# A first attention duo whose maxima are added on TensorE by broadcast weights, with a reordered head

## Chip, cores and metric

The kernel runs on all 8 cores of one Trainium2 chip. Each core takes 4 of the 32 batch rows and there is no traffic between cores. The metric is the device time of the slowest core in microseconds.

## What is computed

One layer of gated cross attention and one gated mixture-of-experts block, in fp32. Cut to what matters:

```python
x = x + tanh(g_xattn) * xattn(layernorm(x), ctx)
x = x + tanh(g_ffn) * moe(layernorm(x))

def xattn(x, context):           # x: (32, 64, 256), 8 heads of 64
    q, k, v = Wq @ x, Wk @ context, Wv @ context
    sim = einsum('bhdi,bhdj->bhij', q, k)      # 256 x 256 for each head
    attn = softmax(sim, axis=-1)
    out = einsum('bhij,bhdj->bhid', attn, v)
    return Wout @ transposed(out) + bout
```

The kernel multiplies the weights first: Wk with Wq gives one 64x64 matrix per head (`mf`), Wv with Wout another (`nf`). So the "keys" of a head are `mf` times the context, and the scores are those keys times the normed x. Scores are held transposed (key position j on partitions, query position i in columns), so the maximum over j, which is subtracted for each i, has to be brought into columns before it can be added.

## The kernel before

**Names.** A core's 4 batch rows b have 8 heads each; a *half* m is 4 heads (8 halves), a *duo* d is 2 heads (16 duos). TensorE works through a list of products, the ring. Each product owns a pair of PSUM banks; of the ring's three pairs one is handed on when its last reader is done. G m are the keys of half m; S s the plain scores of duo s, made only for their maxima; P d the exact scores of duo d, in three products (`duo_products`) and a fourth that adds the maxima; M m the maxima of half m turned into rows; V b the values of batch row b; w d (`weighted`) the sums of values weighted with the exponentials of duo d. `pa_banks` is a fourth pair, which holds the sums of w, and at the start the product of the value weights and V 0.

**What the other engines do.** ScalarE copies the key weights out of PSUM (`key_weights`), the high part of the keys (`keys_high`, kh), the value weights (`value_weights`, nf), the turned maxima (`max_in`, mx), the values (`values_out`, u) and takes the exponentials (`expo`, ex). VectorE takes the low part of the keys (`keys_low`, kl) and the maxima (`maxima`, nmax). GpSimd does the low parts of x and context and the identity (`ident_r`). Every queue's order is written out by hand.

**The head, in TensorE's order:** 18 products on zeros, both key projections, 3 products on zeros, G 0, 4 products on zeros, S 0, S 1, G 1, the value projections, the first duo's own turning of maxima (`first_max_rows`), the products of P 0 and its added maxima, V 0, M 0, S 2, P 1, S 3, G 2, w 0, M 1, the products of P 2, S 4, P 2, then the turns, which begin with S 5 and w 1.

The products on zeros compute nothing. Their number stands in `BUSY`.

The head of ScalarE's queue:

```python
act.dma_start(xc_s[:, 0, 0, :], xc[:, 0, 0, :]).then_inc(x0_in, 16)
act.dma_start(xc_s[:, 0, 1, :], xc[:, 0, 1, :]).then_inc(c0_in, 16)
key_weights(0)
key_weights(1)
keys_high(0)
```

One load of ScalarE's function table is put into the program by the compiler, directly ahead of the first activation, which is that of `key_weights(0)`.

Of the kernel before, what the change touches and what calls it, by code (L numbers as in the profile page):

```python
# [9 lines left out]
ALU = mybir.AluOpType  # L10
# [25 lines left out]
BUSY = {"start": 18, "products": 3, "keys": 4, "tokens": 1}  # L36
# [31 lines left out]


def uses_in(n):  # L70
# [7 lines left out]
    else:  # L78
# [6 lines left out]
HEAD = {("G", 0): 0, ("S", 0): 1, ("S", 1): 2, ("G", 1): 0, ("P", 0): 1, ("M", 0): 2, ("S", 2): 0, ("P", 1): 1, ("S", 3): 2,  # L85
        ("G", 2): 0, ("M", 1): 1, ("S", 4): 1, ("P", 2): 2}
# [36 lines left out]
def build(nc, wqk, wvo, small, xc, xres, w_all, out):  # L123
    with ExitStack() as stack:
# [42 lines left out]
        nmax_first = sb("nmax_first", [P, JB, P], F32R)  # L167
        mx_first = sb("mx_first", [P, N], F32R)
# [65 lines left out]
        mprod = ring_banks[:, 2, :, 0:HEADS // 4 * C].rearrange("p i (k c) -> p i k c", c=C)  # L234
        nprod = pa_banks[:, :, 0:HEADS // 2 * C].rearrange("p o (k c) -> p o k c", c=C)

        wvo_in, small_in, x0_in, c0_in, xc1_in, xc_in, xr_in = (sem(f"{n}_in") for n in ("wvo", "small", "x0", "c0", "xc1", "xc", "xr"))
# [14 lines left out]
        first_values = sem("first_values")  # L252
# [18 lines left out]
        first_maxima = sem("first_maxima")  # L271
        first_in = sem("first_in")
# [49 lines left out]
        def ring_of(use, i):  # L322

            return ring_banks[:, PAIR_OF[RING_AT[use, i]], :, :]
# [46 lines left out]
        first_rows = ring_banks[0:MAX_ROWS, 0, :, N:N + JB * C]  # L371

        ZEROS = 3 + 2
# [5 lines left out]
        def _(sp):  # L379
# [4 lines left out]
            sp.dma_start(kst[:, :], small).then_inc(small_in, 16)  # L384
# [16 lines left out]
        def _(pe):  # L401
# [38 lines left out]
            def keys(banks, m):  # L440
# [4 lines left out]
                if b == 0:  # L445
                    pe.wait_ge(mf_done, i + 1)
                    pe.wait_ge(c0_in, 16)
                    for p in range(2):
                        rows = rows_of(p)
                        heads = mf[rows, 2 * i:2 * i + 2, :].rearrange("r k c -> r (k c)")  # L450
                        mm = pe.matmul(banks[:, p, 0:N], heads, xc_s[rows, 0, 1, :], start=True, stop=True)  # L451
# [12 lines left out]
            def values(banks, b):  # L464

                pe.wait_ge(nh_done, 1)
# [10 lines left out]
            def values_at_once():  # L477

                pe.wait_ge(nf_done, 1)
                for jb in range(JB):  # L480
                    rows = rows_of(jb)
                    mm = pe.matmul(pa[jb], xc_s[rows, 0, 1, P * jb:P * jb + P], nf[rows, :, :].rearrange("r h c -> r (h c)"), start=True, stop=True)
                mm.then_inc(first_values, 1)

            def hi_scores(banks, s):
# [3 lines left out]
                if s == 0:  # L489
                    keep_busy(BUSY["keys"], banks)  # L490
# [11 lines left out]
            def turned_maxima(out, of):  # L502
                for ib in range(JB):
                    for s in range(2):
                        rows = rows_of(s)
                        mm = pe.matmul(out[:, s, C * ib:C * ib + C], of[rows, ib, 0:MAX_ROWS], ident_r[rows, C * s:C * s + C], start=True, stop=True)  # L506
                return mm

            def max_rows(banks, m):

                pe.wait_ge(max_done, 2 * (m + 1))
                return turned_maxima(banks[0:MAX_ROWS, :, 0:JB * C], nmax[m % 2])
# [22 lines left out]
            def duo_scores(banks, d):  # L535

                m, p = divmod(d, 2)
                if d not in (0, 2):
                    duo_products(banks, d)
                if d == 0:  # L540
                    pe.wait_ge(sel_done, SEL)
                    pe.wait_ge(first_in, 1)
                else:
                    pe.wait_ge(mi_done, m + 1)
                rows_in = mx_first if d == 0 else mx[m % 2]
                for g in range(2):
                    rows = rows_of(g)
                    mm = pe.matmul(banks[:, g, :].rearrange("j (b i) -> j b i", i=N), sel[rows, p, :],  # L548
                                   rows_in[rows, :].unsqueeze(1).broadcast_to([C, JB, N]), start=False, stop=True)
                return mm  # L550

            def weighted(d):
# [199 lines left out]
        def _(act):  # L752
# [14 lines left out]
            def keys_high(m):  # L767
# [4 lines left out]
                act.activation(kh[m % 3][:, :, :], ring_of("G", m)[:, :, 0:N], ACT.Copy).then_inc(kh_done, 1)  # L772

            def max_in(m):
# [4 lines left out]
                if m < 2:  # L779
                    act.wait_ge(mz_done, m + 2)  # L780
# [3 lines left out]
            def first_max_in():  # L784
                act.wait_ge(first_maxima, 1)
                act.wait_ge(mz_done, 1)
                act.activation(mx_first[0:MAX_ROWS, :].rearrange("r (b s i) -> r b s i", s=2, i=C),
# [563 lines left out]
```

## Time and profile before

| what | value |
|---|---|
| median of 3 runs | 86.92 us (86.79 to 89.5) |
| the profiled execution's own time | 86.77 us |
| its span on the slowest core (core 3) | 85.0 us |
| spans of the 8 cores | 83.9 to 85.0 us |
| TensorE busy, share of the span | 93% |
| VectorE, ScalarE, GpSimd busy | 72%, 59%, 57% |

The span runs from the first to the last instruction of a core in one profiled execution; the time holds 1.77 us more that lie around it. Times in the rows count from the start of a core's span. A busy TensorE is not TensorE at its peak: ends of its products are modelled and products overlap.

### The profile page before, as it was taken

To read this page: it belongs to the slowest core of one execution; us is meant where nothing else is said; L and a number is where in the kernel's file an instruction comes from. 1 tells how busy PE (TensorE), PEld (TensorE's weight loads), DVE (VectorE), ACT (ScalarE), POOL (GpSimd) and SP (SyncE) were. 2 spreads that over 40 slices of the span, in tenths; PEclk is the share of its full clock that TensorE was granted. 3 is DMA by queue.
4 is the path that set the end of the run, shared out by engine and by line. 5 is a ranking of instruction groups with operands and counts; after the bars stand their busy time and mean duration, and the time that the engine had idled before them with its cause. 6 is when DMAs were issued, how large, how long until landed. Compare 5 with 4: busy or idle time off the path is not lost.

```text
span 85.0 us, 2863 instructions; the slowest of 8 cores (83.9 to 85.0 us)
## 1 busy us (share of the span) xinstructions
PE 79.3 (93%) x1166; PEld 68.5 (81%) x1166; DVE 61.3 (72%) x146; ACT 50.4 (59%) x89; POOL 48.4 (57%) x69
## 2 busy tenths in 40 slices
PE   5999999999999999999999999999999899999940
PEld 3555677987799999899888887799899699999830
DVE  4043978788889779788998559665528997858980
ACT  2324479768696596883988837393154544638610
POOL 7233506963038999896998953808380003666760
PEclk9999999999999999999999999999999999999999
DMA  0708826075452463352300000000000000000003
GB/s 13 212 28 257 179 102 184 9 187 149 165 169 44 165 174 72 136 193 71 118 8 0 4 8 0 0 0 8 0 0 0 0 8 0 0 0 0 0 0 123
DMA packets 2892, 5.92 MB, mean 70 GB/s; under 512 B 320, under 2 KB 1216, under 8 KB 2880
## 3 DMA queue, kind: packets, MB, share of 16 engines
q1 hardware_dynamic: 2592, 5.48, 22.1%
q10 hardware_dynamic: 288, 0.26, 1.2%
q8 instruction: 9, 0.15, 0.7%
q14 instruction: 3, 0.02, 0.1%
HBM read 5.48 MB, written 0.26 MB: 68 GB/s over the span
## 4 chain that ended last, share of the span: by engine, by line
PE 71%; DVE 15%; ACT 5%; issue 4%; POOL 1%; ACTq 0%; DVEq 0%; POOLq 0%
PE pa_banks L570 16%; PE ring_banks L532 11%; PE ring_banks L404 6%; PE ring_banks L498 5%; DVE nmax L957 3%; PE ring_banks L473 3%; PE ring_banks L548 3%; PE ring_banks L461 3%; PE ring_banks L506 3%; PE ring_banks L647 3%; PE ring_banks L648 2%; PE ring_banks L650 2%; DVE x L1119 2%; DVE tgb L1085 2%; PE ring_banks L451 2%
## 5 line engine op out<-in xcount | busy, mean ns | idle before, releaser
L957 DVE TENSOR_REDUCE nmax<-ring_banks 128x4 fp32r<-128x1024 f32 x15 | 18.3, 1223 | 5.4 <-PE ring_banks L498 5.2
L796 ACT ACTIVATE ex<-ring_banks 128x1024 f32<-128x1024 f32 x16 | 16.2, 1026 | 5.3 <-PE ring_banks L548 5.2
L1217 POOL TENSOR_TENSOR w_lo<-w_raw,w_hi 128x768 fp32r<-128x768 f32 x9 | 16.5, 1837 | 4.1 <-ACT w_hi L812 2.4
L570 PEld LDWEIGHTS pa_banks<-u,ex 128*64 128x64 f32 x480 | 14.8, 138 | 2.0 <-ACT ex L796 0.8
L570 PE MATMUL pa_banks<-u,ex 128*64 128x65 f32 x480 | 16.2, 224 | 0.2 <-ACT ex L796 0.2
L1297 POOL TENSOR_TENSOR x<-x,ys 128x256 f32<-128x256 f32 x8 | 5.9, 743 | 7.6 <-ACT ys L895 7.2
L812 ACT ACTIVATE w_hi<-w_raw 128x768 fp32r<-128x768 f32 x9 | 7.4, 843 | 0.0
L532 PE MATMUL ring_banks<-xh,kh 64*128 64x256 f32 x64 | 7.3, 302 | 0.0
L498 PE MATMUL ring_banks<-kh,xh 64*128 64x256 f32 x64 | 7.0, 299 | 0.2 <-ACT kh L772 0.2
L947 DVE TENSOR_TENSOR kl<-ring_banks,kh 128x512 fp32r<-128x512 f32 x8 | 5.5, 686 | 1.8 <-ACT kh L772 1.7
L772 ACT ACTIVATE kh<-ring_banks 128x512 fp32r<-128x512 f32 x8 | 4.8, 597 | 3.3 <-PE ring_banks L451 2.4
L881 ACT ACTIVATE th<-ring_banks 128x256 f32<-128x256 f32 x9 | 3.4, 382 | 5.4 <-PE ring_banks L650 3.6
L532 PE MATMUL ring_banks<-xl,kh 64*128 64x256 f32 x64 | 6.5, 278 | 0.0
L532 PE MATMUL ring_banks<-xh,kl 64*128 64x256 f32 x64 | 6.5, 278 | 0.0
L404 PE MATMUL ring_banks<-zeros 128*1 128x256 f32 x25 | 5.4, 391 | 0.9 <-POOL zeros L1186 0.9
L532 PEld LDWEIGHTS ring_banks<-xh,kh 64*128 64x128 f32 x64 | 5.2, 185 | 1.1 <-ACT u L808 0.7
L498 PEld LDWEIGHTS ring_banks<-kh,xh 64*128 64x128 f32 x64 | 5.2, 185 | 1.2 <-ACT kh L772 0.5
L548 PE MATMUL ring_banks<-mx,sel 64*128 64x512 f32 x30 | 6.0, 391 | 0.0
L1098 DVE SCALAR_TENSOR_TENSOR hs<-th,ring_banks 128x256 f32<-128x256 f32 x9 | 3.7, 411 | 2.5 <-ACT th L881 2.5
L647 PE MATMUL ring_banks<-xth,w_hi 128*128 128x256 f32 x20 | 5.5, 294 | 0.0
L1207 POOL TENSOR_TENSOR cl<-xc_s,ch 128x256 fp32r<-128x256 f32 x3 | 2.2, 739 | 5.5 <-ACT ch L755 5.5
L648 PE MATMUL ring_banks<-xth,w_lo 128*128 128x256 f32 x20 | 5.2, 283 | 0.0
(157 smaller groups left out, 201.9 us busy)
## 6 DMA issues: line engine op xcount, KB each, us to landing
w_raw<-in_w_all SPq DMA_DIRECT2D x9, 384.0 KB, 3.2
xc_s<-in_xc SPq DMA_DIRECT2D x1, 512.0 KB, 5.5
xc_s<-in_xc ACTq DMA_DIRECT2D x2, 128.0 KB, 3.9
wqk_s<-in_wqk SPq DMA_DIRECT2D x2, 128.0 KB, 3.7
wvo_s<-in_wvo SPq DMA_DIRECT2D x1, 256.0 KB, 3.0
xc_s<-in_xc SPq DMA_DIRECT2D x1, 256.0 KB, 4.3
xr<-in_xres SPq DMA_DIRECT2D x1, 256.0 KB, 4.1
out<-x SPq DMA_DIRECT2D x2, 128.0 KB, 1.8
```

Source lines behind the costliest of these rows:

```text
L404: pe.matmul(banks[0:1, 0, 0:N], zeros[:, :], zeros[:, :].broadcast_to([P, N]), start=True, stop=True)
L498: mm = pe.matmul(banks[:, g, N * ib:N * ib + N], xh[b][rows, P * ib:P * ib + P], kh[m % 3][rows, p, :], start=(ib == 0), stop=(ib == JB - 1))
L532: pe.matmul(banks[:, g, N * jb:N * jb + N], w[m % 3][rows, p, P * jb:P * jb + P], moving[b][rows, :], start=(step == 0 and jb == 0), stop= ...
L548: mm = pe.matmul(banks[:, g, :].rearrange("j (b i) -> j b i", i=N), sel[rows, p, :], rows_in[rows, :].unsqueeze(1).broadcast_to([C, JB, N] ...
L570: mm = pe.matmul(units[q:q + COLS, JB * heads.index(h) + ib, :], ex[d % 4][:, g, jb, P * ib + q:P * ib + q + COLS], u[b % 2][:, jb, h, :], ...
L647: pe.matmul(bank_, w1_of(w_hi[e], m, db), xth[:, db, :], start=(db == 0), stop=False)
L648: pe.matmul(bank_, w1_of(w_lo[e], m, db), xth[:, db, :], start=False, stop=False)
L796: act.activation(ex[d % 4][:, :, :, :].rearrange("j g b i -> j g (b i)"), ring_of("P", d), ACT.Exp).then_inc(exp_done, 1)
L812: act.activation(w_hi[e][:, :], w_raw[e][:, :], ACT.Copy).then_inc(wh_done, 1)
L957: dve.tensor_reduce(columns, ring_of("S", s).rearrange("i g (b j) -> i g b j", j=N), AX.X, ALU.max, negate=True).then_inc(max_done, 1)
L1217: pool.tensor_tensor(w_lo[e][:, :], w_raw[e][:, :], w_hi[e][:, :].bitcast(F32), ALU.subtract).then_inc(wl_done, 1)
L1297: pool.tensor_tensor(x1[:, 1, :], x1[:, 1, :], ys[e % 2][:, :], ALU.add).then_inc(y2_done[1], 1)
```

## The change

The head of the program is put in a new order, and the first duo's maxima take another way.

- The maxima of S 0 are kept as they come, one column for each head and block of 128 queries (`nmax_direct`). Four products with that column broadcast over 128 as weights and a repeated identity as the moving operand add them to P 0. The first duo's turning, its copy on ScalarE and the tiles for both go away.
- The second key projection comes after G 0, with 2 products on zeros in place of 4; 13 products on zeros start the queue in place of 18. On ScalarE `key_weights(1)` follows `keys_high(0)`.
- G 1 and S 2 live in `pa_banks`, V 0 in the ring, so that the products of P 0 stand ahead of the value projections and those of P 1 ahead of M 0. G 2 comes after M 1.
- The identity comes in a transfer of its own, issued by ScalarE once x has landed; the rest of the constants stay in SP's queue.

```diff
-BUSY = {"start": 18, "products": 3, "keys": 4, "tokens": 1}
+BUSY = {"start": 13, "products": 3, "keys": 2, "tokens": 1}
...
+PA_PAIR = RING_PAIRS
+AHEAD = (0, 1, 2)
...
-HEAD = {("G", 0): 0, ("S", 0): 1, ("S", 1): 2, ("G", 1): 0, ("P", 0): 1, ("M", 0): 2, ("S", 2): 0, ("P", 1): 1, ("S", 3): 2,
-        ("G", 2): 0, ("M", 1): 1, ("S", 4): 1, ("P", 2): 2}
+HEAD = {("G", 0): 0, ("S", 0): 2, ("S", 1): 1, ("G", 1): PA_PAIR, ("P", 0): 0, ("M", 0): 1, ("S", 2): PA_PAIR, ("P", 1): 2, ("S", 3): 1, ("V", 0): 0,
+        ("M", 1): 1, ("G", 2): 0, ("P", 2): 2, ("S", 4): 1}
...
-            sp.dma_start(kst[:, :], small).then_inc(small_in, 16)
+            sp.dma_start(kst[:, P:K_COLS], small[:, P:K_COLS]).then_inc(small_in, 16)
...
             def value_projections():
 
                 pe.wait_ge(wvo_in, 16)
+                pe.wait_ge(kh_done, 2)
...
-            def first_max_rows():
-
+            def direct_maxima(banks):
+
+                pe.wait_ge(consts_done, 1)
                 pe.wait_ge(max_done, 1)
-                pe.wait_ge(kh_done, 2)
-                pe.wait_ge(consts_done, 1)
-                pe.wait_ge(zero_done, ZEROS)
-                turned_maxima(first_rows, nmax_first).then_inc(first_maxima, 1)
+                for g in range(2):
+                    for ib in range(JB):
+                        mm = pe.matmul(banks[:, g, :].rearrange("j (b i) -> j b i", i=N)[:, :, P * ib:P * ib + P],
+                                       nmax_direct[:, g, ib:ib + 1].broadcast_to([P, P]), ident_r[:, :].unsqueeze(1).broadcast_to([P, JB, P]),
+                                       start=False, stop=(ib == JB - 1))
+                return mm
...
                 pe.wait_ge(exp_done, d + 1)
                 if k == 0:
                     pe.wait_ge(u_done, b + 1)
+                if d == 0:
+                    pe.wait_ge(max_done, 3)
...
             keep_busy(BUSY["start"], ring_of("G", 0))
-            for i in range(2):
-                key_projections(i)
+            key_projections(0)
             ring("G", 0)
+            key_projections(1)
+            keep_busy(BUSY["keys"], ring_of("S", 0))
             ring("S", 0)
             ring("S", 1)
             ring("G", 1)
+            pe.wait_ge(kl_done, 1)
+            duo_products(ring_of("P", 0), 0)
             value_projections()
-            first_max_rows()
+            ring("P", 0)
             pe.wait_ge(max_done, 1)
-            duo_products(ring_of("P", 0), 0)
-            ring("P", 0)
-            values_at_once()
+            duo_products(ring_of("P", 1), 1)
             ring("M", 0)
             ring("S", 2)
             ring("P", 1)
             ring("S", 3)
+            ring("V", 0)
+            pe.wait_ge(exp_done, 2)
+            duo_products(ring_of("P", 2), 2)
+            ring("M", 1)
             ring("G", 2)
             weighted(0)
-            ring("M", 1)
-            pe.wait_ge(max_done, 4)
-            duo_products(ring_of("P", 2), 2)
+            ring("P", 2)
             ring("S", 4)
-            ring("P", 2)
...
+            act.wait_ge(x0_in, 16)
+            act.dma_start(kst[:, 0:P], small[:, 0:P]).then_inc(ident_in, 16)
             key_weights(0)
+            keys_high(0)
             key_weights(1)
-            keys_high(0)
+            keys_high(1)
             act.wait_ge(mf_done, 2)
             act.activation(mh[:, :, :], mf[:, :, :], ACT.Copy).then_inc(mh_done, 1)
-            keys_high(1)
             value_weights()
-            first_max_in()
             act.wait_ge(small_in, 16)
             act.activation(tg[:, :], kst[:, K_GATE:K_GATE + 2], ACT.Tanh).then_inc(tanh_done, 1)
             expo(0)
             max_in(0)
             context_high(1)
+            expo(1)
             values_out(0)
-            expo(1)
+            max_in(1)
             keys_high(2)
-            max_in(1)
...
                 if m == 1:
-                    dve.wait_ge(first_in, 1)
+                    dve.wait_ge(nf_done, 1)
...
-            pool.wait_ge(small_in, 16)
+            pool.wait_ge(ident_in, 16)
```

## Rows read from the trace of the kernel before

**Rows 1.** The page's first line.

```profile
span 85.0 us, 2863 instructions; the slowest of 8 cores (83.9 to 85.0 us)
```

**Rows 2.** TensorE, timeline to 8.1: start, us, engine, line, product, [idle <-releaser].

```profile
0.87 4.00 PE L404 MATMUL ring_banks<-zeros 128*1 128x256 f32 x18 [0.87 <-POOL zeros L1186]
...
4.80 1.12 PE L412 MATMUL ring_banks<-wqk_s 64*64 64x64 f32 x16
...
5.85 0.80 PE L404 MATMUL ring_banks<-zeros 128*1 128x256 f32 x3
...
6.58 0.81 PE L451 MATMUL ring_banks<-xc_s,mf 64*128 64x256 f32 x4
...
7.32 0.60 PE L404 MATMUL ring_banks<-zeros 128*1 128x256 f32 x4
...
8.09 0.73 PE L498 MATMUL ring_banks<-kh,xh 64*128 64x256 f32 x8 [0.17 <-ACT kh L772]
```

**Rows 3.** ScalarE and its queue (ACTq), timeline.

```profile
1.15 0.46 ACTq L830 DMA_DIRECT2D xc_s<-in_xc  x1
...
1.64 1.28 ACT L760 ACT_TABLE_LOAD   x1 [1.64 <-PEq L1343]
...
5.54 0.70 ACT L760 ACTIVATE mf<-ring_banks 128x128 f32<-128x128 f32 x2 [2.62 <-PE ring_banks L412]
...
7.44 0.60 ACT L772 ACTIVATE kh<-ring_banks 128x512 fp32r<-128x512 f32 x1 [1.20 <-PE ring_banks L451]
...
10.21 0.60 ACT L765 ACTIVATE nf<-pa_banks 128x512 f32<-128x512 f32 x1
...
11.76 1.02 ACT L796 ACTIVATE ex<-ring_banks 128x1024 f32<-128x1024 f32 x1 [0.59 <-PE ring_banks L548]
...
12.74 0.38 ACT L781 ACTIVATE mx<-ring_banks 97x256 fp32r<-97x256 f32 x1
...
13.32 1.11 ACT L808 ACTIVATE u<-pa_banks,tg 128x1024 f32<-128x1024 f32 x1
```

**Rows 4.** VectorE, timeline.

```profile
4.33 0.43 DVE L927 BATCH_NORM_STATS2 bn<-xc_s 128x6 f32<-128x256 f32 x1 [2.59 <-DMA xc_s<-in_xc]
...
8.68 1.22 DVE L957 TENSOR_REDUCE nmax_first<-ring_banks 128x4 fp32r<-128x1024 f32 x1
...
11.12 0.69 DVE L947 TENSOR_TENSOR kl<-ring_banks,kh 128x512 fp32r<-128x512 f32 x1
```

**Rows 5.** The chain that ended last, from 9.5 to 18.9: start, us, what.

```profile
9.52 0.62 PE pa_banks L422 x32
...
10.26 0.36 PE ring_banks L506 x4
10.62 0.79 PE ring_banks L532 x12
11.41 0.32 PE ring_banks L548 x2
11.73 0.83 PE pa_banks L482 x3
...
13.05 1.24 DVE nmax L957
...
14.34 0.62 PE ring_banks L461 x6
...
17.82 1.08 PE pa_banks L570 x32
```

**Rows 6.** Core 2's timeline: its x lands later than core 3's.

```profile
4.57 0.43 DVE L927 BATCH_NORM_STATS2 bn<-xc_s 128x6 f32<-128x256 f32 x1 [2.84 <-DMA xc_s<-in_xc]
```

**Rows 7.** Line 451 on core 6: ns min/median/max of one, first and last start.

```profile
L451 PE MATMUL ring_banks<-xc_s,mf x8: 376/428/480, 5.6 to 8.1; 64*128 64x256 f32 x8
```

**Rows 8.** Two chained products with full 128x128 weights and 256 columns, timeline.

```profile
67.80 0.28 PE L647 MATMUL ring_banks<-xth,w_hi 128*128 128x256 f32 x1
67.92 0.28 PE L648 MATMUL ring_banks<-xth,w_lo 128*128 128x256 f32 x1
```

More of the change, by code:

```diff
@@ L251, in build @@
         nf_done = sem("nf_done")
-        first_values = sem("first_values")
         nh_done = sem("nh_done")
@@ L322, in ring_of, with keys_of @@
         def ring_of(use, i):
-            return ring_banks[:, PAIR_OF[RING_AT[use, i]], :, :]
+            pair = PAIR_OF[RING_AT[use, i]]
+            return pa_banks[:, :, :] if pair == PA_PAIR else ring_banks[:, pair, :, :]
+        def keys_of(m):
+            return ring_of("G", m)[:, :, N:2 * N] if PAIR_OF[RING_AT["G", m]] == PA_PAIR else ring_of("G", m)[:, :, 0:N]
         def filled(eng, use, i):
@@ L450, in keys @@
                         heads = mf[rows, 2 * i:2 * i + 2, :].rearrange("r k c -> r (k c)")
-                        mm = pe.matmul(banks[:, p, 0:N], heads, xc_s[rows, 0, 1, :], start=True, stop=True)
+                        mm = pe.matmul(keys_of(m)[:, p, :], heads, xc_s[rows, 0, 1, :], start=True, stop=True)
                     return mm
@@ L464, in values @@
             def values(banks, b):
+                if b == 0:
+                    pe.wait_ge(nf_done, 1)
+                    for jb in range(JB):
+                        rows = rows_of(jb)
+                        mm = pe.matmul(banks[:, jb, :], xc_s[rows, 0, 1, P * jb:P * jb + P], nf[rows, :, :].rearrange("r h c -> r (h c)"), start=True, stop=True)
+                    return mm
                 pe.wait_ge(nh_done, 1)
@@ L475, in values @@
                 return mm
[L477 to L483, printed above, removed]
             def hi_scores(banks, s):
@@ L500, in hi_scores, with max_rows @@
                 return mm
-            def turned_maxima(out, of):
+            def max_rows(banks, m):
+                pe.wait_ge(max_done, 2 * (m + 1))
+                if m == 0:
+                    pe.wait_ge(zero_done, ZEROS)
                 for ib in range(JB):
@@ L505, in turned_maxima @@
                         rows = rows_of(s)
[L506 removed]
+                        mm = pe.matmul(banks[0:MAX_ROWS, s, C * ib:C * ib + C], nmax[m % 2][rows, ib, 0:MAX_ROWS], ident_r[rows, C * s:C * s + C], start=True, stop=True)
                 return mm
[L509 to L514 removed]
+            def direct_maxima(banks):
+                pe.wait_ge(consts_done, 1)
                 pe.wait_ge(max_done, 1)
[L517 to L520 removed]
+                for g in range(2):
[3 more added lines that the diff above has]
+                                       start=False, stop=(ib == JB - 1))
+                return mm
             def duo_products(banks, d):
@@ L537, in duo_scores @@
                 m, p = divmod(d, 2)
-                if d not in (0, 2):
+                if d not in AHEAD:
                     duo_products(banks, d)
                 if d == 0:
+                    return direct_maxima(banks)
+                if d == 1:
                     pe.wait_ge(sel_done, SEL)
[L542 to L545, printed above, removed]
+                pe.wait_ge(mi_done, m + 1)
                 for g in range(2):
@@ L548, in duo_scores @@
                     mm = pe.matmul(banks[:, g, :].rearrange("j (b i) -> j b i", i=N), sel[rows, p, :],
-                                   rows_in[rows, :].unsqueeze(1).broadcast_to([C, JB, N]), start=False, stop=True)
+                                   mx[m % 2][rows, :].unsqueeze(1).broadcast_to([C, JB, N]), start=False, stop=True)
                 return mm
@@ L771, in keys_high @@
                 filled(act, "G", m)
-                act.activation(kh[m % 3][:, :, :], ring_of("G", m)[:, :, 0:N], ACT.Copy).then_inc(kh_done, 1)
+                act.activation(kh[m % 3][:, :, :], keys_of(m), ACT.Copy).then_inc(kh_done, 1)
             def max_in(m):
@@ L919, in _ @@
         def _(dve):
-            for t in (nmax_first, *nmax):
+            for t in nmax:
                 dve.memset(t[:, :, :].bitcast(F32), 0.0).then_inc(zero_done, 1)
@@ L954, in maxima @@
                 filled(dve, "S", s)
-                to = nmax_first if s == 0 else nmax[m % 2]
-                columns = to[:, :, :].rearrange("i b (g p c) -> i g b p c", p=2, c=STEP)[:, :, :, p, 0]
+                columns = (nmax_direct[:, :, :] if s == 0 else
+                           nmax[m % 2][:, :, :].rearrange("i b (g p c) -> i g b p c", p=2, c=STEP)[:, :, :, p, 0])
                 dve.tensor_reduce(columns, ring_of("S", s).rearrange("i g (b j) -> i g b j", j=N), AX.X, ALU.max, negate=True).then_inc(max_done, 1)
@@ L1188, in _ @@
             pool.memset(eps[:, :], EPS).then_inc(ve_done, 1)
-            for t in (mx_first, *mx):
+            for t in mx:
                 pool.memset(t[:, :].bitcast(F32), 0.0).then_inc(mz_done, 1)
```

30 lines of the change are left out of this document (8 added, 22 removed).

## The prediction, made before the changed kernel had run

> **What bounds the kernel now.** I read the page's first line and the spans by core, then the chain that ended last, then the timeline of the first 19 us engine by engine, because the change touches nothing behind w 1. The slowest core is core 3 with 85.0 us [rows 1]; 1.77 us lie around the span (86.77 - 85.0). The median of the runs, 86.92, stands 0.15 above that execution, so I sum against 86.77 and carry the result to the median as it is.
>
> The head has two stretches. The first runs to S 0 at 8.09: 18 products on zeros, both key projections, three more products on zeros, G 0 [rows 2]. G 0 starts at 6.58 right behind the zeros, though the key weights were copied from 5.54 on [rows 3]. The second runs from S 0 to w 1 at 17.82, 9.73 us, and from w 1 to the end of the span are 67.2 us. The reader should see in [rows 5] that the second stretch is TensorE almost from end to end: one step follows the other, and where VectorE's maxima take a place in the chain (13.05) TensorE itself was busy with other products until about 14.3. An edit there can win what TensorE's own products cost, and little more.
>
> **First stretch: when S 0 starts.** Removed: five zeros, (4.00 - 0.42) / 17 = 0.21 us each [rows 2], so TensorE reaches the first projection up to 1.05 us earlier if its weights are there; the second projection and its share of 1.12 us move behind G 0, into the 0.65 us in which TensorE waits for kh anyway. By TensorE alone G 0 could start near 5.4 to 5.8.
>
> But ScalarE gets new work ahead of `key_weights(0)`. Its queue now waits for x, issues the identity's transfer, and only then comes to the table load, which stands directly ahead of the first activation. In the trace of before that load starts at 1.64, 0.03 after the second transfer's issue has ended (1.15 + 0.46), so it keeps the queue's order; it took 1.28 and nobody noticed, since ScalarE then idled 2.62 us until 5.54 [rows 3]. That cover goes. On core 3 x lands at 4.30 (VectorE's statistics start at 4.33 on it, [rows 4]): issue 0.46, load 1.28 with 0.05 of gaps gives 6.09, the copy of one half 0.30, so G 0 starts near 6.4 in place of 6.58. From G 0 to S 0 it took 1.51 on core 3 [rows 2]; S 0 then comes at 7.9 in place of 8.09, a gain of 0.2.
>
> The slowest core need not be the same. On core 2 x lands at 4.55 [rows 6]: the same sum gives G 0 at 6.65 and S 0 at 8.1. So the last core's S 0 stays about where it was, at 8.1. What waits behind ScalarE's new wait is the whole chain of the head; what waits behind its DMA issue is nothing else.
>
> The other moves of the first stretch I cost at nothing. The two memsets that go lie ahead of 4.3, where both engines wait for x. `key_weights(1)` delays S 1 by some 0.05, within the gap of its neighbours. The identity is wanted near 10.8 and issued near 4.8: six microseconds, where x took 3.6 from issue to landing. On SP's queue only a shorter remainder of the constants stays, so what stands behind it goes out as before; the value weights, which share the engines with the identity, are wanted 2 us behind S 0.
>
> **Second stretch: S 0 to w 1**, in us behind S 0. TensorE no longer waits for kl ahead of G 1. S 0 and S 1 take 0.55 without the modelled end of the last, G 1 0.65 (as G 0 at full pace), so G 1 ends near 1.2, the products of P 0 (0.79) near 2.0, the value projections (0.62) near 2.7; they wait for the second kh (0.60, [rows 3]), done near 1.9. The four direct products have full weights and 256 columns. No row shows weights broadcast from one column; the nearest are chained products at 0.12 [rows 8], so 0.48; the lower bound is the narrower L548 pair's 0.32, the upper twice 0.48 if such weights load slowly. They replace L506 (0.36) and L548 (0.32) [rows 5]: a gain of 0.2, with -0.3 and +0.4 as bounds. P 0 is full at 3.3.
>
> Now ScalarE is late, not TensorE. nf starts when the value projections are through, 2.76, ends 3.36; the small tanh follows; the first exponential runs 3.5 to 4.5, where it ran 3.67 to 4.69 before. The copy of mx (0.38) ends 4.85. P 1's last product needs that copy: TensorE has done the products of P 1, M 0 and S 2 by 4.55 and waits 0.35. S 2 itself waits for the second kl, which now waits for nf on VectorE (3.4 to 4.1, duration 0.69 in [rows 4]); statistics and the next maxima queue behind it, but those start near 4.8, as before (13.05 is 4.96), so this costs nothing. P 1 and S 3 end 5.35, V 0 (0.83 to 0.9) 6.3. The second exponential runs 5.35 to 6.4, and the new wait for it holds the products of P 2 about 0.1; M 1, G 2 and w 0 queue behind that. The copy of u (1.11) comes only then, 6.5 to 7.6. G 2 takes V 0's banks and so waits for that copy, which it did not before: M 1 ends 7.5, so 0.15 to 0.25 is lost. G 2 (0.62) ends 8.25, w 0 (1.08, as w 1) 9.3; its wait for the third maximum, done near 6.0, is free. Then P 2's last product, S 4 and S 5 (0.25 each), the last of which waits some 0.1 for the third kl. w 1 starts near 10.1.
>
> Sum: 9.73 - 0.2 (direct maxima) + 0.35 + 0.1 + 0.2 + 0.1, less roundings of 0.2 = 10.1, that is 0.35 later relative to S 0. If half of those stalls is hidden and the direct products cost their lower bound, the stretch is 9.4; if all stand and the products cost the upper bound, 10.5.
>
> **Total.** Core 2: 8.1 + 10.1 + 67.2 = 85.4, plus 1.77 is **87.2 us**. Core 3 gives 7.9 + 10.1 + 67.2 = 85.2.
>
> **Two rules weighed.** First the table. The row has 1.28 us for the load and nothing behind it that could show more, since ScalarE idled then [rows 3]. The Trainium skill (ScalarE: Activation LUTs, What ACT_TABLE_LOAD costs) adds a drain of about 1.38 us to each switch. By the row the sum stays as above; by that rule it would be about 88.6.
>
> Second the clock. On core 3 the zeros' 256 columns come every 0.21 us up to 6.2 and every 0.11 from 7.3 ((0.60 - 0.27) / 3), 1.2 and then 2.4 GHz [rows 2]; TensorE had been fed without a pause of more than 0.2 us from 0.87 until then. On core 6 no L451 product exceeds 0.48 us, so there the rise came before 5.6 [rows 7]. The Trainium skill (TensorE: Matmul & The Clock Gate, What's actually happening) says that the throttled state is the default and that activity releases it, which speaks against fewer products on zeros. The sum above takes the rise to come as it did.
>
> **Rivals.**
>
> *The clock comes late (25%).* In the changed kernel TensorE is idle between the zeros' end (0.87 + 13 x 0.21 = 3.6) and the landing of the first weights (somewhere between 3.8 and the 4.8 at which they were first used; I take 4.2), and again from about 5.6 to 6.4, while ScalarE loads its table. If on one of the eight cores the rise falls behind S 0, G 0 costs about 0.6 more (0.81 less a modelled end of 0.2, at half pace), the projection and zeros behind it push S 0 by another 0.5, and S 0, S 1 and part of G 1 cost 0.5 more: 1.6 us, **88.8**. It decides from the point at which a core starts S 0 at the lower level. For it: the rises of cores 3 and 6 lie over a microsecond apart, so it depends on the core's luck, and one of eight is enough. Against it: the pauses are short, and nothing in the trace shows a rise put off by one.
>
> *The table load does not sit behind the wait (12%).* If the program places it ahead of the identity's transfer, `key_weights(0)` follows the first projection. With its weights there at 4.2 that projection ends at 4.9, the three zeros 5.6; G 0 at 5.75, S 0 near 7.25, then w 1 at 17.3, end 84.5, **86.3**. Against it: the order seen in [rows 3].
>
> *The load is followed by a drain (6%).* A pause behind it of up to 2.6 us would have been hidden before; here any of it delays the whole head. Half of that is 1.3, so **88.5**; the rule named above is this one.
>
> *TensorE's stalls in the second stretch do not appear (8%).* Then w 1 comes 9.4 behind S 0: **86.5**.
>
> **How the numbers follow.** The forecast, no measurable change with a lean to slower, holds 49%. The range reaches to 86.0 (the early table load, with hidden stalls in part) and to 88.9 (the late clock or the drain). About 2% is what a measurement of this kernel can tell from no change: below 85.2 lies only the early table load with every stall hidden and more, 5%; above 88.66 lie half of the late clock, part of the drain and mishaps of their sum, 20%; 75% between.
>
> **What the profile would show.** Right: the table load starts behind the third ScalarE transfer near 4.8 and ends near 6.1, the first mf copy directly behind it, TensorE idle ahead of L451 on ScalarE; exponentials, the copy of u and G 2 in one chain; from S 0 to w 1 about 10.1. Wrong: a load that still starts at 1.64; zeros or L451 products at the half pace behind 7 us on some core; direct products further than 0.12 apart; G 2 that does not wait for u.

## The result: slower by 2.7%, outside the forecast

| what | before | after |
|---|---|---|
| median of the comparison (6 runs each) | 87.72 us (86.79 to 89.5) | 90.09 us (88.93 to 95.25) |
| ratio | | 1.0273, 95% [1.0205, 1.0341] |
| profiled execution: time, span | 86.77, 85.0 us | 90.74, 88.6 us |
| spans of the 8 cores | 83.9 to 85.0 us | 84.4 to 88.6 us |

The forecast was 87.2 us with 86.0 to 88.9. The ratio is that of the fast executions, and the profiled one of the changed kernel (90.74 us) is not among its three (88.93, 89.89 and 90.09), but in those 3, 5 and 6 of the eight cores took over 86 us, where four do here and none in the profile of before. Before, the eight cores ended within 1.1 us of one another; after, they lie 4.2 us apart, and the mean granted clock, 0.99 or more everywhere, does not tell the long cores from the short ones (the view by core, span and mean granted clock):

```profile
core 0: 88.6 us, clock 0.993
core 1: 84.7 us, clock 0.996
...
core 5: 84.4 us, clock 1.000
core 6: 87.5 us, clock 0.997
```

From w 1 to the end every core takes 67.1 to 67.2 us (before 67.2 to 67.4). All of the difference lies ahead of w 1, and it falls into two parts, which two cores show. First core 0, TensorE's timeline, to set against [rows 2]:

```profile
0.88 2.93 PE L405 MATMUL ring_banks<-zeros 128*1 128x256 f32 x13 [0.88 <-POOL zeros L1181]
5.42 0.69 PE L413 MATMUL ring_banks<-wqk_s 64*64 64x64 f32 x8 [1.62 <-DMA wqk_s<-in_wqk]
...
8.01 1.22 PE L453 MATMUL ring_banks<-xc_s,mf 64*128 64x256 f32 x4 [1.17 <-ACT mf L763]
9.17 0.69 PE L413 MATMUL ring_banks<-wqk_s 64*64 64x64 f32 x8
...
10.30 1.22 PE L496 MATMUL ring_banks<-kh,xh 64*128 64x256 f32 x8
11.32 1.03 PE L453 MATMUL pa_banks<-xc_s,mf 64*128 64x256 f32 x4
```

G 0 (L453) takes 1.22 here and 0.81 in [rows 2]; S 0 and S 1 (L496) take 1.22 where L498 took 0.73. These products run at the lower level: their 256 columns come every 0.21 us, which is 1.2 GHz, as in the zeros of the start ((2.93 - 0.42) / 12), and not every 0.11, which is 2.4. The level is read from this pace alone, since the profile's granted clock is 1.00 for core 0 between 8 and 12 us as well. It lasts until behind 11.7; from 12.3 on the pace is full. From G 0 to S 0 it is 2.29 us. Core 1, the same view:

```profile
5.87 0.70 PE L453 MATMUL ring_banks<-xc_s,mf 64*128 64x256 f32 x4 [0.71 <-ACT mf L763]
6.50 0.45 PE L413 MATMUL ring_banks<-wqk_s 64*64 64x64 f32 x8
6.88 0.38 PE L405 MATMUL ring_banks<-zeros 128*1 128x256 f32 x2
7.27 0.77 PE L496 MATMUL ring_banks<-kh,xh 64*128 64x256 f32 x8
```

Here all of it runs at 2.4 GHz, and G 0 to S 0 takes 1.40. The eight cores fall into these two kinds with nothing between them:

| core | x lands | TensorE idle ahead of G 0 | G 0 | S 0 | G 0 to S 0 | S 0 to w 1 |
|---|---|---|---|---|---|---|
| 0 | 6.00 | 1.17 | 8.01 | 10.30 | 2.29 | 11.14 |
| 3 | 3.50 | 0.35 | 5.51 | 7.81 | 2.30 | 11.12 |
| 6 | 4.62 | 0.74 | 6.63 | 8.93 | 2.30 | 11.45 |
| 7 | 3.37 | 0.40 | 5.56 | 7.85 | 2.29 | 11.13 |
| 1, 2, 4, 5 | 3.54 to 4.24 | 0.71 to 1.25 | 5.55 to 6.25 | 6.95 to 7.65 | 1.40 | 10.26 |

In what follows a core is late when S 0 starts at the lower level. A late clock costs 0.9 us ahead of S 0 and 0.86 to 1.19 behind it. The idle time ahead of G 0 does not tell late cores from the others: two of the late ones have the shortest. On the four other cores the second stretch still takes 10.26 where before had 9.65 to 9.67 on six of its cores; that is the second part, +0.6 us. (Core 0's late x, 6.00, is no part of the change: one core of the kernel with the direct products alone had 6.23. So cores are compared from G 0 on.)

The table load did what was forecast. ScalarE on core 0, to set against [rows 3]:

```profile
6.02 0.34 ACTq L826 DMA_DIRECT2D kst<-in_small  x1
6.39 1.28 ACT L763 ACT_TABLE_LOAD   x1 [6.39 <-DMA xc_s<-in_xc]
7.68 0.28 ACT L763 ACTIVATE mf<-ring_banks 128x128 f32<-128x128 f32 x1
```

The load sits behind the third transfer, and the copy of mf starts 0.01 us behind its end. The second stretch as the chain of core 1 has it (start, us, what), to set against [rows 5]:

```profile
9.94 0.66 PE ring_banks L517 x4
10.61 0.91 PE ring_banks L532 x12
...
11.67 0.39 ACT mx L784
12.07 0.14 issue
12.20 0.50 PE ring_banks L547 x2
...
13.82 1.13 ACT u L802
14.96 0.04 issue
15.00 0.62 PE ring_banks L463 x6
```

In [rows 5] no step of ScalarE is in the chain; here mx (0.39) and u (1.13) are, each with TensorE waiting for it: P 1's last product (L547) and G 2 (L463).

### The profile page after: what moved, and what is told of

It is laid out like the page before. It is cut to its first block, busy times and chain, and to the rows that moved or that the text cites. A ratio compares the mean times of both kernels' runs of the same rounds, so it can differ in the third digit from the quotient of the medians.

```text
span 88.6 us, 2843 instructions; the slowest of 8 cores (84.4 to 88.6 us)
## 1 busy us (share of the span) xinstructions
PE 79.9 (90%) x1157; PEld 68.6 (77%) x1157; DVE 61.1 (69%) x145; ACT 50.6 (57%) x88; POOL 48.1 (54%) x68
## 2 busy tenths in 40 slices
DMA packets 3036, 5.92 MB, mean 67 GB/s; under 512 B 464, under 2 KB 1360, under 8 KB 3024
## 3 DMA queue, kind: packets, MB, share of 16 engines
q1 hardware_dynamic: 2592, 5.42, 20.9%
## 4 chain that ended last, share of the span: by engine, by line
PE 65%; DVE 13%; ACT 8%; DMA 6%; issue 4%; POOL 1%; ACTq 0%; DVEq 0%; POOLq 0%
PE pa_banks L571 15%; PE ring_banks L532 10%; DMA xc_s<-in_xc 6%; PE ring_banks L496 5%; PE ring_banks L547 3%; PE ring_banks L481 3%; PE ring_banks L463 3%; PE ring_banks L648 2%; DVE x L1114 2%; PE ring_banks L651 2%; PE ring_banks L649 2%; DVE tgb L1080 2%; PE ring_banks L508 2%; DVE nmax L952 2%; DVE kl L942 2%
## 5 line engine op out<-in xcount | busy, mean ns | idle before, releaser
L952 DVE TENSOR_REDUCE nmax<-ring_banks 128x4 fp32r<-128x1024 f32 x14 | 17.0, 1222 | 4.3 <-PE ring_banks L496 4.2
L942 DVE TENSOR_TENSOR kl<-ring_banks,kh 128x512 fp32r<-128x512 f32 x7 | 4.8, 686 | 3.2 <-ACT kh L775 3.2
L496 PE MATMUL ring_banks<-kh,xh 64*128 64x256 f32 x60 | 6.8, 318 | 0.0
L547 PE MATMUL ring_banks<-mx,sel 64*128 64x512 f32 x30 | 6.2, 406 | 0.2 <-ACT mx L784 0.2
L496 PEld LDWEIGHTS ring_banks<-kh,xh 64*128 64x128 f32 x60 | 5.2, 202 | 1.1 <-ACT kh L775 0.4
L775 ACT ACTIVATE kh<-ring_banks 128x512 fp32r<-128x512 f32 x7 | 4.2, 594 | 2.8 <-PE ring_banks L463 1.5
L802 ACT ACTIVATE u<-ring_banks,tg 128x1024 f32<-128x1024 f32 x4 | 4.5, 1117 | 1.6 <-PE ring_banks L481 1.5
L405 PE MATMUL ring_banks<-zeros 128*1 128x256 f32 x18 | 4.3, 411 | 0.9 <-POOL zeros L1181 0.9
```

Source lines behind the costliest of these rows:

```text
L496: mm = pe.matmul(banks[:, g, N * ib:N * ib + N], xh[b][rows, P * ib:P * ib + P], kh[m % 3][rows, p, :], start=(ib == 0), stop=(ib == JB - 1))
L942: dve.tensor_tensor(kl[m % 3][:, :, :], keys_of(m), kh[m % 3][:, :, :].bitcast(F32), ALU.subtract).then_inc(kl_done, 1)
L952: dve.tensor_reduce(columns, ring_of("S", s).rearrange("i g (b j) -> i g b j", j=N), AX.X, ALU.max, negate=True).then_inc(max_done, 1)
```

## The experiments

The theory: (a) the late clock makes 1.6 of the 2.7%, and it comes from fewer products on zeros together with the table load's delay; (b) the new order puts two copies of ScalarE into the chain; (c) the direct products cost more than what they replace. The main rival to (a) was that the table load by itself delays the head. Ratios stand against runs of before on the same chip; G 0 to w 1 is the sum that shows a change of the head whatever the landing of x. It is 11.06 us before (1.40 + 9.66) and 11.66 on the cores of after whose clock rose in time.

### The clock and the table load

**The zeros put back.** Of the changed kernel only the line of counts is edited.

```diff
-BUSY = {"start": 13, "products": 3, "keys": 2, "tokens": 1}
+BUSY = {"start": 18, "products": 5, "keys": 4, "tokens": 1}
```

> The changed kernel with more products on zeros: 18, 5 and 4 in place of 13, 3 and 2, so that TensorE is fed nearly without a pause up to G 0; the late table load of ScalarE stays. Clock theory (the time was lost because TensorE idled early and stayed at the lower level on some cores): G 0 to S 0 takes 1.4 us on every core in place of 2.3 on four of eight, and the time falls by 1.8 to 2.5 us from the changed kernel's 90.1, to 87.6 to 88.3. Table theory (the load behind the wait for x is the loss by itself): the time stays within 0.3 of 90.1.

Measured: 1.0111 [1.0006, 1.0216], from two executions. No core is late: G 0 to S 0 takes 1.55 on all eight (after has 1.40 with two zeros fewer in it), S 0 to w 1 10.24 to 10.27. Core 0, whose x landed at 4.53, TensorE's timeline:

```profile
0.87 4.00 PE L405 MATMUL ring_banks<-zeros 128*1 128x256 f32 x18 [0.87 <-POOL zeros L1181]
4.80 0.46 PE L413 MATMUL ring_banks<-wqk_s 64*64 64x64 f32 x8
...
6.54 0.70 PE L453 MATMUL ring_banks<-xc_s,mf 64*128 64x256 f32 x4 [0.63 <-ACT mf L763]
```

The first projection (L413) takes 0.46 directly behind the zeros, where core 0 of after took 0.69. TensorE still waits 0.63 us for the table (mf) ahead of G 0, and the clock does not fall in that pause.

**The table load put first.** Of the changed kernel, the identity's transfer moves behind the first key weights.

```diff
-            act.wait_ge(x0_in, 16)
-            act.dma_start(kst[:, 0:P], small[:, 0:P]).then_inc(ident_in, 16)
             key_weights(0)
+            act.dma_start(kst[:, 0:P], small[:, 0:P]).then_inc(ident_in, 16)
```

> The changed kernel with the identity's transfer issued behind the first copy of key weights, so that nothing stands between x's transfers and the table load; the 13, 3 and 2 products on zeros stay. Both theories: the load starts again near 1.6 and G 0 near 5.7. Table theory: about 86.5. Clock theory: TensorE idles less, only from 3.6 to about 4.2, but still starts with fewer products; some cores may still rise late and the time lies between 86.5 and 88.5, depending on how many do.

Measured: 1.0125 [1.0035, 1.0214], from three executions. The load starts at 1.64, G 0 comes at 4.76 to 5.92 on the seven cores with x by 4.3. Two cores are late (G 0 to S 0 2.29 on both). The identity is issued later here too, which the last part of the next section comes back to.

**Both.** The same move with 18, 3 and 4 products on zeros.

> The changed kernel with the identity's transfer moved as in the run beside it and the products on zeros as before, 18, 3 and 4. Clock theory: no core rises later than before; S 0 comes no later than before on any core, and with a second stretch 0.6 us longer (10.26 in place of 9.66 on the cores at full clock) the time is 87.0 to 87.5. Table theory: the same as with 13, 3 and 2.

Measured: 1.0121 [1.0062, 1.0180], at lowest 87.79 us where 87.0 to 87.5 were expected. S 0 starts at full pace on every core and S 0 to w 1 is 10.24 to 10.54, but on three cores the rise falls into G 0, and G 0 to S 0 takes 1.72 to 1.78 in place of 1.55. So the four ways are

| | 13 zeros at the start | 18 |
|---|---|---|
| table load behind x | 1.0273 (after), 4 late cores | 1.0111, none |
| table load first | 1.0125, 2 late cores | 1.0121, none |

Where one edit is in place, the other adds nothing that these intervals could show. The intervals of 1.0273 and 1.0111 overlap a little at their ends; the late cores tell them apart. With the table first, fewer zeros let G 0 start earlier (5.35 against 6.15, the medians of the seven cores whose x landed by 4.6), which may pay for the late cores; with the table behind x, G 0 can't start earlier, and only the late clock is left. The earlier start is measured; that it pays for just the late cores is my reading.

**Thirteen zeros alone**, in the kernel before.

```diff
-BUSY = {"start": 18, "products": 3, "keys": 4, "tokens": 1}
+BUSY = {"start": 13, "products": 3, "keys": 4, "tokens": 1}
```

> The kernel before with 13 products on zeros at the start in place of 18 and nothing else changed. Clock theory: TensorE now idles from 3.6 until its first weights land near 4.2, and on some of the eight cores the full pace comes late; those cores take 2.3 us from G 0 to S 0 in place of 1.4, and the time is 1 to 2% above the kernel before. Rival (the late clock needs the second pause too, behind ScalarE's table load): no core is late, the first projection starts up to 0.6 us earlier, and the time is 0.2 to 0.5 us below the kernel before.

Measured: 1.0064 [1.0014, 1.0114], less than the 1 to 2% expected. S 0 starts at the lower level on cores 0, 1, 3 and 4 (G 0 to S 0 2.10 on three of them, 1.63 on core 3), and G 0 starts at 5.42 to 5.81 on the cores with early weights. Core 1, TensorE's timeline:

```profile
0.87 2.93 PE L404 MATMUL ring_banks<-zeros 128*1 128x256 f32 x13 [0.87 <-POOL zeros L1186]
3.74 1.41 PE L412 MATMUL ring_banks<-wqk_s 64*64 64x64 f32 x16
5.08 0.80 PE L404 MATMUL ring_banks<-zeros 128*1 128x256 f32 x3
5.81 1.23 PE L451 MATMUL ring_banks<-xc_s,mf 64*128 64x256 f32 x4
```

No pause appears in this stretch, and G 0 still runs at 1.2 GHz. A pause of TensorE is thus not needed for a late clock. But cores 0 and 3 are another case, as core 0's timeline shows:

```profile
5.66 0.45 PE L412 MATMUL ring_banks<-wqk_s 64*64 64x64 f32 x8 [1.85 <-DMA wqk_s<-in_wqk]
...
7.11 1.22 PE L451 MATMUL ring_banks<-xc_s,mf 64*128 64x256 f32 x4
```

There the weights landed late, TensorE stood 1.85 us behind its 13 zeros, ran the projection at full pace (0.45) and was back at half pace by G 0: the clock had risen and fell again. On core 3, behind a pause of 1.43, it fell between G 0 and S 0.

Over all fourteen profiles, S 0 starts at the lower level on 10 of 24 cores with 13 zeros at the start, on 2 of 16 with 16, and on none of 72 with 18, table load early or late (on a few of these the rise comes within G 0 or right behind it). So the number of zeros at the start decides whether cores are late. Which cores are hit, and by what the 13 zeros miss the rise on a core like core 1, is not shown.

**The identity's transfer alone**, in the kernel before: the transfer on ScalarE as in the change, zeros as before.

> The kernel before with the identity's transfer taken out of SP's queue and put behind the arrival of x on ScalarE's, nothing else changed: 18, 3 and 4 products on zeros. The load of the function table starts near x's landing plus 0.4 and both copies of key weights come behind it. Table term of the sum: G 0 comes 0.3 to 0.6 us later on the cores whose x lands last, 0.3 to 0.6 us in all, ratio about 1.005. Clock theory adds: the pause of TensorE ahead of G 0 lies behind 18 products, so no core is late. Rival: the pause alone makes cores late, ratio 1.02.

Measured: 0.9995 [0.9938, 1.0052]. The load starts at 4.01 to 4.76, G 0 at 5.95 to 6.58, no core is late, S 0 to w 1 is 9.65 to 9.70 on seven cores. ScalarE on core 1:

```profile
4.24 0.34 ACTq L832 DMA_DIRECT2D kst<-in_small  x1
4.60 1.28 ACT L760 ACT_TABLE_LOAD   x1 [4.60 <-DMA xc_s<-in_xc]
5.89 0.45 ACT L760 ACTIVATE mf<-ring_banks 128x128 f32<-128x128 f32 x2
```

The rival falls, and so does the expected loss of 0.3 to 0.6 us: with 18 zeros the delayed load by itself costs nothing that can be measured, because 18 zeros, two projections and three zeros fill TensorE to 6.0 anyway.

### The second stretch

**The direct products alone**, in the kernel before. Beside the lines shown, the first duo's tiles and semaphores go.

```diff
-            first_max_rows()
...
                 if d == 0:
+                    return direct_maxima(banks)
...
-            first_max_in()
```

> The kernel before with one part of the change alone: the first duo's maxima added by four products with broadcast weights, in place of turning, copy and selection. As predicted (four products at 0.12 in place of 0.68): from S 0 to w 1 9.45 us in place of 9.66, ratio 0.9975. By the spacing read in the changed kernel (0.66 for the four): 9.65, no change. Rival: the missing copy on ScalarE and the earlier low keys shorten the stretch by more, 9.3.

Measured: 1.0038 [0.9983, 1.0093]. The ratio can't tell, but the stretch can: 9.84 to 9.87 on seven cores (one 9.94), 9.66 before, so +0.2 us, longer than each of the three lengths expected. The four products in this kernel, core 3, TensorE's timeline:

```profile
10.66 0.75 PE L514 MATMUL ring_banks<-ident_r,nmax_direct 128*128 128x256 f32 x4
11.34 1.13 PE L477 MATMUL pa_banks<-nf,xc_s 64*128 64x512 f32 x4
```

and what they replace, on core 3 of before:

```profile
10.26 0.36 PE L506 MATMUL ring_banks<-ident_r,nmax_first 64*97 64x64 f32 x4
10.43 0.51 PE L532 MATMUL ring_banks<-xh,kh 64*128 64x256 f32 x4
...
11.23 0.50 PE L548 MATMUL ring_banks<-mx_first,sel 64*128 64x512 f32 x2
11.54 1.02 PE L482 MATMUL pa_banks<-nf,xc_s 64*128 64x512 f32 x3
```

From one start to the next group's start, the direct products hold TensorE for 11.34 - 10.66 = 0.68 us. The turned way held it for 10.43 - 10.26 = 0.17 and 11.54 - 11.23 = 0.31, together 0.48. The difference has the size of the +0.2, but it is not the whole account. V 0 (L477, L482) comes only 0.10 later behind S 0 than before, since 0.12 us of idle time ahead of L506 went with the turning; the other 0.10 is lost behind it, where V 0 holds TensorE for 0.56 up to M 0 in place of 0.46.

**The products of P 1 behind M 0**, on the version with both edits above.

```diff
+            ring("M", 0)
             pe.wait_ge(max_done, 1)
             duo_products(ring_of("P", 1), 1)
-            ring("M", 0)
             ring("S", 2)
```

> The changed kernel with the zeros of before and the identity's transfer behind the first key weights (as in the third experiment), and with the products of the second duo moved from ahead of the turned maxima M 0 to behind them, so that TensorE has work while ScalarE copies the maxima in. If the wait of P 1 for that copy (about 0.25 us, and what TensorE loses around it) is what made the second stretch longer, the stretch from S 0 to w 1 falls from 10.25 to 9.9 or 10.0 us and the ratio to about 1.008. Rival: ScalarE's own chain (exponential, copy, context, exponential, values out, keys) sets the end of the stretch, so that the products only move from one place to another: S 0 to w 1 stays at 10.2 to 10.3.

Measured: 1.0120 [0.9999, 1.0242], from two executions. S 0 to w 1 falls to 10.12 to 10.19 on five cores (the other three take 10.35 to 11.06), by 0.1: less than expected of this edit and more than the rival's nothing. ScalarE reaches mx at 11.56 on core 1 behind nf, the tanh and the exponential, so TensorE waits for it still.

**G 2 ahead of M 1**, in addition: banks traded, keys copied ahead of the maxima.

```diff
-        ("M", 1): 1, ("G", 2): 0, ("P", 2): 2, ("S", 4): 1}
+        ("G", 2): 1, ("M", 1): 0, ("P", 2): 2, ("S", 4): 1}
...
-            ring("M", 1)
             ring("G", 2)
+            ring("M", 1)
...
-            max_in(1)
             keys_high(2)
+            max_in(1)
```

> As the one with the products behind M 0, and in addition the keys G 2 stand ahead of the turned maxima M 1 (the two trade their pairs of banks, and ScalarE copies the keys before the maxima), so that G 2 no longer waits for the values to be copied out. If that wait (15.0 less 13.82 is the copy itself, and nothing else runs on TensorE beside it) is the other cause, S 0 to w 1 falls by a further 0.2 to 0.3 us, to about 9.7, and the ratio comes to about 1.003. Rival: M 1 and w 0 then wait for the same copy in its place, and the stretch stays where the run before left it, within 0.1.

Measured: 1.0086 [1.0036, 1.0136]. S 0 to w 1 is 9.86 to 9.94 on six cores, 0.26 less than the run before; the ratio of 1.003 that was expected did not come. The chain of core 0 has no wait for u any more; G 2 and M 1 run beside that copy:

```profile
11.18 0.39 ACT mx L784
...
12.43 0.86 PE ring_banks L472 x4
...
13.31 0.97 PE ring_banks L532 x12
14.28 0.35 PE ring_banks L463 x6
14.63 0.23 PE ring_banks L508 x4
```

How far this accounts for the second part is told by G 0 to w 1, since in these versions the second projection and four zeros lie between G 0 and S 0 (1.55, where the changed kernel with two zeros has 1.40): 11.80 with both edits above, 11.69 with P 1's products behind M 0, 11.43 with G 2 ahead of M 1, against 11.06 before and in the split of the keys alone (below). Of these 0.74 us 0.1 goes to the products ahead of M 0 and 0.26 to G 2 behind u. Of the 0.37 left over the direct products by themselves are 0.2; the last 0.17 has no experiment, and its cause stays open. The likely place is the copy of mx, which is still in the chain above.

One core of this run shows what the change's early transfer of the identity guards against. With the transfer behind the first key weights, it was issued at 5.55 on core 1 among the large transfers on SyncE, and it landed at 11.87. GpSimd and TensorE there:

```profile
11.95 0.55 POOL L1244 TENSOR_SCALAR ident_r<-kst 128x128 fp32r<-128x128 f32 x1 [5.22 <-DMA kst<-in_small]
```

```profile
12.60 1.19 PE L517 MATMUL ring_banks<-ident_r,nmax_direct 128*128 128x256 f32 x4 [2.46 <-issue]
```

TensorE stood for 2.46 us with full pace before it, and the products behind the pause take 1.19 in place of 0.73: the clock had fallen, and w 1 came 14.69 behind S 0. In after, with the transfer issued at 3.4 to 6.0, the identity landed at 5.9 to 8.2 and no product waited for it on any core.

### A version of the parts that hold

**The split of the keys alone**, in the kernel before.

```diff
-            for i in range(2):
-                key_projections(i)
+            key_projections(0)
             ring("G", 0)
+            key_projections(1)
+            keep_busy(BUSY["keys"], ring_of("S", 0))
```

> The kernel before with one part of the change alone: the second key projection behind G 0 and its copy behind the first kh; zeros 18, 3, 4, maxima, banks and transfers as before. Theory that the reorder of the keys is sound and only the rest costs: G 0 comes 0.4 us earlier, the second stretch stays at 9.7, the time falls by 0.4 to about 86.5. Rival: the copy of the second weights delays S 1 and G 1 by as much, no change.

Measured: 0.9951 [0.9895, 1.0007]. G 0 to w 1 is 1.55 + 9.51 = 11.06 on four cores, the same as before (on the others inputs or constants landed late); 18 zeros hold G 0 where it was, and the 0.4 us expected did not come.

**The split with 16, 2 and 4 zeros.**

> A candidate to beat both: the kernel before with the second key projection behind G 0 and 16, 2 and 4 products on zeros, so that TensorE's zeros end near the landing of the first weights and G 0 waits only for its own copy. If the clock rises as in the kernel before: S 0 near 6.9 to 7.3, from S 0 to w 1 9.5, ratio 0.985 to 0.99. If 16 are too few: one or two cores late, 2.3 us from G 0 to S 0 there, ratio 1.01.

Measured: 0.9877 [0.9760, 0.9994], from two executions, so only just clear of 1 and not settled. G 0 comes at 5.09 to 5.58 (before 5.63 to 6.58), on one core the rise comes behind G 0 (2.0 to S 0), and S 0 to w 1 lies between 9.51 and 10.19.

**The identity in its own transfer, and row 1 ahead of the constants**, in addition.

```diff
-            sp.dma_start(kst[:, :], small).then_inc(small_in, 16)
             sp.dma_start(xc_s[:, 1, :, :], xc[:, 1, :, :]).then_inc(xc1_in, 16)
+            sp.dma_start(kst[:, P:K_COLS], small[:, P:K_COLS]).then_inc(small_in, 16)
...
             key_weights(0)
+            act.dma_start(kst[:, 0:P], small[:, 0:P]).then_inc(ident_in, 16)
```

> The kernel before with the second keys' projections split behind G 0 and with 16, 2 and 4 zeros (the version of the eighth run), and with the identity in a transfer of its own on ScalarE behind the first key weights, and row 1 of the inputs ahead of the other constants on SyncE, so that the context of row 1 lands earlier. If the longer second stretch of some cores in the eighth run (up to 10.19 beside 9.51) came from that row's late landing, all eight cores show 9.5 to 9.6 and the ratio is 0.980 to 0.985. Rival: the landing is set by the traffic of the eight cores and not by the order on the queue; then the spread of the cores stays as it was and the ratio stays at 0.988 or rises to 1.00 where a core's clock comes late.

Measured: 0.9963 [0.9865, 1.0060], from two executions. Row 1 lands earlier (8.4 to 10.7 on the six cores with early inputs), S 0 to w 1 is 9.51 to 9.61 on four cores, but two cores are late, and on two more the rise comes behind G 0 (1.98 and 1.99 from G 0 to S 0). One of the late ones, core 0, had stood 1.81 us for its weights, ran G 0 at full pace and fell back behind it. So 16 zeros are not enough on every core either.

**Row 1 alone on the engines**, on the split with 18, 3 and 4 zeros.

```diff
+            sp.wait_ge(xc1_in, 16)
             sp.dma_start(xc_s[:, 2:B, :, :], xc[:, 2:B, :, :]).then_inc(xc_in, 16)
```

> The kernel before with the second keys' projections behind G 0 and 18, 3 and 4 zeros (the fourth experiment), and one edit more: SyncE waits for row 1 of the inputs before it issues the remaining rows, which nothing needs before 22 us, so that the two transfers no longer share the DMA engines. If the longer second stretches of the fourth and eighth runs (9.6 to 10.2 beside 9.5 us) come from a late row 1, it lands by about 9.5 instead of 9.4 to 11.4 us, all cores whose first inputs land by 5 us show 9.5 from S 0 to w 1, and the ratio is 0.980 to 0.988. Rival: the traffic of the other cores sets the landing, or the constants ahead of row 1 do; then row 1 lands where it did, the spread stays, and the ratio stays at 0.99 to 1.00, while the remaining rows land 2 us later at no price.

Measured: 0.9957 [0.9909, 1.0005]; six cores have 9.51 to 9.55. Row 1 lands at 9.04 to 10.14 on the cores with inputs by 5 us, so the edit does what it says, but the ratio is that of the split alone. (On core 2 the rise came behind G 0: 1.86 to S 0.) The two cores that stay long show why, in the waits of TensorE (engine, line, waited for: us in total, times, longest), core 1 and core 7:

```profile
PE ring_banks L505 <- POOL ident_r L1250: 0.8, 1, 0.8
```

```profile
PE ring_banks L505 <- POOL ident_r L1250: 0.4, 1, 0.4
```

The wait is for the constants with the identity in them, not for row 1, and so it was in the split with 16 zeros:

```profile
PE ring_banks L504 <- POOL ident_r L1249: 0.8, 1, 0.8
```

I had read those stretches as a late row 1; that was wrong. The combination that follows from it, the split with an identity that is issued early and a table load that doesn't wait for it, was not tried.

## Why the prediction was wrong, point by point

- **The step that failed** is the sentence "The sum above takes the rise to come as it did", said of TensorE's clock. It did not: on four of eight cores S 0 started at the lower level, which was the first rival, with 25%. Its price was near: 1.6 us forecast, 0.9 ahead of S 0 and 0.86 to 1.19 behind it measured, 1.8 to 2.1 in all. Its total of 88.8 fell short of 90.09 by that, by the second stretch (below), and by what follows under the sum. The argument "nothing in the trace shows a rise put off" rested on two cores of a trace in which TensorE had never been fed less. The rule of the Trainium skill that was cited against it (TensorE: Matmul & The Clock Gate, What's actually happening), a throttled default and activity that releases it, is what the zeros put back bear out: no late core with 18, two to four of eight with 13. That core 1 with 13 zeros alone, fed without a pause from 0.87 on, had not risen when S 0 began at 7.91 is not explained by it.
- **The pauses** were put forward as the rival's cause. They are not needed (core 1 with 13 zeros alone has none), with 18 zeros the same pause ahead of G 0 did no harm, and in the changed kernel late cores have pauses ahead of G 0 as short as 0.35 and others up to 1.25. Falls of a clock that had risen were seen behind longer pauses (1.43 to 2.46 us, for weights or an identity that landed late), in other runs. What makes a core miss the rise stays open.
- **Table load: right.** Load 0.03 us behind the third transfer, mf right behind it, G 0 at the landing plus 2.0 us. From 4.30 the sum gave 6.4, core 2's 4.24 gave 6.25. The rival with a drain is refuted here: the trace has 0.01 us between load and copy. By the Trainium skill (ScalarE: Activation LUTs, What ACT_TABLE_LOAD costs), as the prediction read it, it would have been about 1.38; the page gives that for a switch to a different set, and this is the first load of the program.
- **Direct products: wrong in sign.** A gain of 0.2 was forecast, a loss of 0.2 measured, inside the bounds (a gain of 0.4 to a loss of 0.3). Their own pace was as assumed (0.12 apart), but a first step of 0.22 and a last one of 0.21 lose 0.2 us around the group, and the chain's entries of what they replace, 0.36 and 0.32, hold modelled ends: by starts they are 0.17 and 0.31.
- **Second stretch: right in its mechanism, short by 0.2, and that in part by luck.** The forecast of 10.1 stood on the chain's 9.73, which counts to the chain's row of w 1; there the changed kernel has 17.60 - 7.27 = 10.33 on core 1 (10.26 by first starts). P 1 waits for mx by 0.25 in place of 0.35, u leads to G 2 as said. With the loss of 0.2 in place of the gain the sum would have been 10.5, so the other terms were too large by about 0.15, and the two errors partly cancel. The 0.2 taken off for roundings had no row.
- **The sum.** Core 6's x landed at 4.62, near core 2's 4.55: 8.93 in place of 8.1 (late clock), 11.45 in place of 10.1 (late clock 1.19, the stretch itself 0.16), 67.2 behind: 87.5, where 85.4 was forecast. With 1.77 around it that is 89.3, still 0.8 below the median of 90.09. In the profiled execution 2.1 us lay around the span in place of 1.77, and its slowest core had x at 6.00; for the median the rest is open.

## What to carry to other kernels

A product on zeros that seems to buy nothing may hold up the clock of the slowest of eight cores; look at the start-up on every core, and price its loss on the one that has it. When a step is moved to make another earlier, look for what else keeps the other from starting: here fewer zeros brought G 0 forward only while the table load was out of the way. To compare two ways of doing a small step, take the time from its first start to the next group's start, not the durations of a chain, and look at the groups on both sides too.

## What the runs showed of the hardware

- With the same 13 products on zeros, begun at 0.87 or 0.88 on all cores, the pace of 2.4 GHz was there by 4.3 us on cores 2 and 5 of after and came behind 9.2 us on cores 0, 3, 6 and 7; with 18 S 0 started at full pace on every core of the changed kernel in four profiles. It is not always the same cores: in six executions of the changed kernel the cores over 86 us differ.
- Pauses of up to 1.25 us left the clock up (core 2 of after, ahead of G 0). Behind pauses of 1.43 and 1.85 us (cores 3 and 0 with 13 zeros alone) products ran at full pace first and were back at half pace by S 0 and by G 0; behind one of 2.46 us (above) they were at half pace at once.
- The landing of one small transfer spreads more when it is issued later, among the large ones: the identity, 64 KB, landed 1.9 to 2.7 us behind its issue on the eight cores of after, and 1.9 to 6.3 us behind it in the version with G 2 ahead of M 1, where the transfer stands behind the first key weights (2.0 to 4.0 in the version with both edits, where it stands there too). That the large ones delay it is likely and was not tested by itself.
